# Cross-attention and spiking FFN on one core: another opening, scores ahead of projections, the row maximum ahead of the add to X, and the fourth Q in p_y

## The chip, the cores and the metric

The kernel runs on one core of a Trainium2 chip. The metric is the device time of one execution in microseconds (us), lower is better. Engines are named as in the profile: PE (TensorE), DVE (VectorE), ACT (ScalarE), POOL (GpSimd), SP (the queue that issues most DMAs).

## What is computed

Sixteen batches of 128 tokens, model width 256, 16 heads of 16, FFN width 1024, all in float32:

```
x = x + xattn(layernorm(x), ctx, ctx)       # softmax(Q K^T / 4) V, then w_o, with biases
y = square(relu(layernorm(x) @ W_fc.T)) @ W_proj.T
x = x + (spikes of 5 leaky steps driven by y) / 5
```

The spike count is a step function of y, so the kernel keeps float32 accuracy: every operand of a projection is split into a high part (float32r) and a rest, and a product takes three matmuls (high by high, high by rest, rest by high; L825, L826, L827).

## The kernel before, in words

Two batches make a group (GB = 2, 256 tokens), so there are G = 8 groups, 16 batches, and 64 quarters: a quarter is four heads of one batch. Every engine runs its own program, and all of them are written as one loop over a step number u, from -22 to 90. Each operation has a start step: at step u the quarter, batch or group whose start falls on u is handled. A group takes GQ = 8 steps. Within a step the operations of one engine stand in a fixed order, and each engine's queue is strictly in order, so the order of the text is the order of the queue. Semaphores tie the engines together.

The operations that matter here, with their names and the step of their first unit:

- `T_NORM1`, `T_XT` (-22, -20): ACT normalises x (`xn`), PE transposes it into the bank `p_t` (L834), ACT copies the high part `xt_hi`, DVE takes the rest `xt_lo`. `T_CTX` (-17): ACT copies `ctx_hi`, one step later POOL takes `ctx_lo` (L443).
- `T_QK` (Q at -13, K at -14) and `T_V` (-10): projections. K and V go to the one bank `p_mm`; Q of the first three groups (`FILL_GROUPS = 3`) goes to `p_y`, the bank that the FFN's second product uses later, and Q of the others to `p_mm` too. `mm_reader` is the semaphore of the last reader of `p_mm`; a new writer waits for it. Lists named `LEAD_...` bring single groups forward by so many steps.
- The first group keeps K and Q in float32 (`K_first`, and `Q_first`, which DVE fills in eight pieces of L699, two a step from step -9). The others have Q and K in three bf16 parts (`parts`), which SP stacks into the tiles `Q` and `K` by six DMAs each (L339 to L344, semaphores `stacked`).
- `T_S1` (-8): PE forms the scores of quarter i = u + 8 (L1014), two banks in turn (`p_s`, `p_g`) until the FFN starts at u = 18, one bank after that. `T_MAX` (-7): DVE takes the row maximum (L722). After four quarters, POOL splits the maximum into three bf16 parts in five small operations (`T_MSPLIT`, L431 to L435), PE transposes them (`T_MT`, L1055), ACT copies them out (`m_rows`), and SP's DMA (L322) puts them into three more rows of `Q`, beside which `K` has three rows of ones. So the transposed scores (`T_ST` = 0, L862, L866, L870) come out with the maximum subtracted.
- ACT takes the exponential, DVE or POOL the low half of it (`prob_lo`: L781 on DVE in quarters 0 and 2 of a batch, L422 on POOL in 1 and 3), PE multiplies by V (`T_PV` = 2), DVE sums and divides (`T_OEV` = 6, L708, L799), PE transposes (`T_OT` = 7), ACT and DVE split (`att_hi`, `att_lo` L727), PE multiplies by w_o (`T_OP` = 8) into `p_mm`, and DVE adds that to X (L715).
- The FFN runs from u = 18 on: `T_G` 18 to 24, `T_H` 21 to 27, then the spikes.
- Weights are split once: w_k and w_q before or at the first step, w_v at step -13 (ACT) and -12 (DVE), w_o at -2 and -1, w_fc in four slices from step -4. `statistics` and `aggregate` (DVE) and `deviation` (POOL) form mean and variance of X: for groups 0, 1, 2 and 3 together, and 4 to 7 together (statistics in two halves, one deviation).
- POOL writes the rows of ones of the three `K` buffers (L403): the first at the start, the others at steps -10 and -6. `warm(8)` (L844) are eight matmuls on the identity that compute nothing.

PE's queue in a step has this order: transposed scores, G, H, Q and K projections, V projection, transpose of the attention, the product of b_v and w_o (once, L971), the w_o product, transpose of xn2, warm, scores, PV, transpose of xn, transpose of the maximum.

## Time and profile before

| | |
|---|---|
| median of 3 runs | 265.6 us (264.51 to 267.2) |
| the profiled execution, its own time | 264.44 us |
| its span in the trace | 262.6 us |
| PE busy | 237.2 us (90%) |
| DVE busy | 188.2 us (72%) |
| ACT busy | 150.1 us (57%) |
| POOL busy | 134.3 us (51%) |
| mean granted TensorE clock | 0.991 |

The span is the profiled execution from its first to its last instruction; 1.84 us of its time lie around it. Busy shares are averages over a start, a stretch that fills the pipeline, a steady part with the FFN, and an end. The granted clock is told as a share of 2.4 GHz: 1.00 is 2.4 GHz, 0.50 is 1.2 GHz.

### The profile page before, as it was taken

The numbers are of one execution on the slowest core, as the hardware profiler recorded it, in microseconds if no ns is written. First come the engines' busy times: TensorE is split into PE (matmuls) and PEld (weight loads), VectorE is DVE, ScalarE is ACT, GpSimd is POOL, SyncE is SP. The second block draws the span as 40 slices with busy tenths as digits, with TensorE's granted clock in tenths as the row PEclk, the third lists the DMA queues.
The fourth block names the chain that finished last, engine by engine and source line by source line (L and its number), as shares of the span: only waits on it lengthen the run. The fifth ranks groups of instructions, "written<-read, shape, count | busy, mean of one in ns | idle before, by whom it ended". The sixth has DMA issues, their size and how long they took to land.

```text
span 262.6 us, 6268 instructions
## 1 busy us (share of the span) xinstructions
PE 237.2 (90%) x2388; PEld 220.5 (84%) x2388; DVE 188.2 (72%) x368; ACT 150.1 (57%) x294; POOL 134.3 (51%) x209
## 2 busy tenths in 40 slices
PE   6669789977779799999999999999899999999990
PEld 6569579976769799999999999999799999999980
DVE  5478877879597674768896889787969848753516
ACT  3654646546574857485748574757566566345430
POOL 6548537779568364636583658375545615020000
PEclk9979999999999999999999999999999999999998
DMA  6693605642341404130414040514010010010111
GB/s 201 190 349 101 171 15 177 151 122 79 85 109 38 121 25 123 43 100 25 122 42 142 22 122 2 146 32 113 2 42 4 0 44 0 2 41 0 44 40 40
DMA packets 22398, 21.19 MB, mean 81 GB/s; under 512 B 3040, under 2 KB 22112, under 8 KB 22368
## 3 DMA queue, kind: packets, MB, share of 16 engines
q1 hardware_dynamic: 22368, 20.79, 27.3%
q8 instruction: 19, 0.31, 0.5%
q14 instruction: 11, 0.09, 0.1%
HBM read 7.47 MB, written 2.10 MB: 36 GB/s over the span
## 4 chain that ended last, share of the span: by engine, by line
PE 74%; DVE 18%; issue 4%; ACT 2%; POOL 1%; POOLq 0%; DVEq 0%
PE p_y L907 19%; PE p_g L825 6%; PE p_mm L825 6%; PE p_g L826 5%; PE p_g L827 5%; PE p_mm L826 5%; PE p_mm L827 5%; PE p_s L1014 4%; PE p_st L870 4%; PE p_t L834 3%; DVE row_max L722 3%; PE p_o L1036 2%; PE p_st L866 2%; PE p_o L1038 2%; DVE prob L781 2%
## 5 line engine op out<-in xcount | busy, mean ns | idle before, releaser
L907 PE MATMUL p_y<-w_proj_raw,h_act 128*128 128x256 f32 x240 | 58.8, 384 | 0.0
L422 POOL TENSOR_TENSOR prob<-prob 128x512 f16<-128x512 f32 x32 | 38.7, 1208 | 37.8 <-ACT prob L506 37.8
L722 DVE TENSOR_REDUCE row_max<-p_s 128x4 f32<-128x512 f32 x52 | 35.6, 684 | 17.9 <-PE p_s L1014 17.2
L506 ACT ACTIVATE prob<-p_st 128x512 f32<-128x512 f32 x64 | 38.1, 595 | 16.4 <-PE p_st L866 8.3
L907 PEld LDWEIGHTS p_y<-w_proj_raw,h_act 128*128 128x128 f32 x240 | 43.2, 190 | 4.6
L825 PE MATMUL p_g<-x_hi,w_fc_hi 128*128 128x256 f32 x128 | 39.3, 307 | 0.0
L826 PE MATMUL p_g<-x_lo,w_fc_hi 128*128 128x256 f32 x128 | 36.1, 282 | 0.0
L827 PE MATMUL p_g<-x_hi,w_fc_lo 128*128 128x256 f32 x128 | 36.1, 282 | 0.0
L546 ACT ACTIVATE h_act<-p_g 128x512 f32<-128x512 f32 x32 | 19.0, 595 | 29.1 <-PE p_g L827 29.1
L781 DVE TENSOR_TENSOR prob<-prob 128x512 f16<-128x512 f32 x32 | 26.7, 834 | 0.0
L825 PEld LDWEIGHTS p_g<-x_hi,w_fc_hi 128*128 128x128 f32 x128 | 24.3, 190 | 0.3
L826 PEld LDWEIGHTS p_g<-x_lo,w_fc_hi 128*128 128x128 f32 x128 | 24.4, 191 | 0.1
L827 PEld LDWEIGHTS p_g<-x_hi,w_fc_lo 128*128 128x128 f32 x128 | 24.3, 190 | 0.0
L1036 PE MATMUL p_o<-V,prob 128*128 128x49 bf16 x256 | 22.0, 186 | 0.6 <-DVE att L708 0.5
L870 PE MATMUL p_st<-Q,K 99*128 99x128 bf16 x224 | 21.7, 219 | 0.3 <-ACT prob L506 0.3
L655 DVE SCALAR_TENSOR_TENSOR spikes<-y_in,spikes 128x512 f32<-128x512 f32 x28 | 21.6, 772 | 0.2
L1038 PE MATMUL p_o<-V,prob 128*128 128x49 bf16 x256 | 21.6, 184 | 0.0
L390 POOL TENSOR_SCALAR var_eps<-mean_var 128x2 f32<-128x2 f32 (+2 forms) x12 | 3.8, 313 | 33.5 <-DVE mean_var L788 27.7
L513 ACT ACTIVATE h_act<-h_act 128x512 f32<-128x512 f32 x32 | 20.0, 626 | 0.2
L715 DVE TENSOR_TENSOR X<-p_mm,X 128x256 f32<-128x256 f32 x16 | 6.8, 425 | 18.1 <-PE p_mm L827 18.1
L1014 PE MATMUL p_s<-K,Q 96*128 96x128 bf16 x192 | 18.8, 220 | 0.8 <-DVE row_max L722 0.8
L1036 PEld LDWEIGHTS p_o<-V,prob 128*128 128x128 bf16 x256 | 18.1, 97 | 1.3 <-DVE att L708 0.9
(131 smaller groups left out, 629.1 us busy)
## 6 DMA issues: line engine op xcount, KB each, us to landing
K<-parts SPq DMA_DIRECT2D x42, 128.0 KB, 2.4
Q<-parts SPq DMA_DIRECT2D x42, 128.0 KB, 2.4
ctx_raw<-ctx_t SPq DMA_DIRECT2D x8, 256.0 KB, 2.5
out<-X SPq DMA_DIRECT2D x7, 256.0 KB, 2.1
X<-x SPq DMA_DIRECT2D x1, 1024.0 KB, 7.4
w_fc_raw<-wfc_t SPq DMA_DIRECT2D x1, 1024.0 KB, 9.4
w_proj_raw<-wproj_t SPq DMA_DIRECT2D x1, 1024.0 KB, 8.3
X<-x SPq DMA_DIRECT2D x2, 256.0 KB, 3.6
```

Of the source, the lines that this page charges most:

```text
L422: nc.gpsimd.tensor_tensor(prob_lo[:, i % PB, :], prob[:, i % PB, :], prob_hi[:, i % PB, :], ALU.subtract).then_inc(plo_pool_done, 1)
L506: nc.scalar.activation(prob[:, i % PB, :], p_st[:, :], ACT.Exp, scale=SCALE).then_inc(exp_done, 1)
L722: nc.vector.tensor_reduce(row_max[:, n % 3, HQ * q:HQ * (q + 1)], scores(i), AX.X, ALU.max).then_inc(max_done, 1)
L781: nc.vector.tensor_tensor(prob_lo[:, i % PB, :], prob[:, i % PB, :], prob_hi[:, i % PB, :], ALU.subtract).then_inc(plo_done, 1)
L825: nc.tensor.matmul(dst, w[0], x[0], start=first, stop=False)
L826: nc.tensor.matmul(dst, w[0], x[1], start=False, stop=False)
L827: return nc.tensor.matmul(dst, w[1], x[0], start=False, stop=last)
L870: last = nc.tensor.matmul(p_st[:, S * h:S * (h + 1)], K[0:ROWS_M, g % QKB, HQ * q + h, toks], Q[0:ROWS_M, g % QKB, HQ * q + h, toks], star ...
L907: return nc.tensor.matmul(y_bank(g, k), h_act[:, buf, j, S * k:S * (k + 1)], W_raw["proj"][:, 2 * i + j, :], start=2 * i + j == 0 and (k = ...
L1014: last = nc.tensor.matmul(scores(i)[:, h, :], weights, moving, start=True, stop=True)
L1036: nc.tensor.matmul(p_heads[:, bank, h, :], prob_hi[:, i % PB, S * j:S * (j + 1)], v, start=True, stop=False)
L1038: last = nc.tensor.matmul(p_heads[:, bank, h, :], prob_lo[:, i % PB, S * j:S * (j + 1)], v, start=False, stop=True)
```

## The change

Four things, all of them in the order of operations. No arithmetic changes but where a piece of work runs.

1. The opening. w_v is split at step -15 on both engines (`T_WV`). The rows of ones of the second and third K buffer are copied from the first by two DMAs of SP, issued behind the loads of X and ahead of those of w_o and w_fc. x of the second and third group is normalised and transposed later or earlier (`LEAD_NORM`, `LEAD_XT`), the second group's Q goes to step -5 (from -6), its K stays at -7, its V goes to -4 (from -2). The second group's `ctx_lo` is taken by DVE, behind the first V rest. Statistics and deviation are formed group by group (seven times, at steps up to 31), the w_fc slices start at step 0 (from -4), the product of b_v and w_o is at step 1 (from -1), and the add of the bias to X two steps later. The first maximum's rows are sent by a DMA that ACT issues behind its own copy.
2. In steps -6 to 17 PE forms the scores right behind the transposed scores, ahead of the projections and all the rest. In the other steps their place stays.
3. On DVE the row maximum of a step stands ahead of the add to X of that step.
4. `FILL_GROUPS` is 4: the fourth group's Q goes to `p_y` as well.

```diff
-    T_V, T_XB = -10, 1
+    T_V, T_XB = -10, 3
-    LEAD_X, LEAD_QK = [0, -2], [0, 1]
-    T_STATS1, T_DEV1, T_ONES, T_WO = [-17, -9, 2, 5], [-15, -8, 6], [-10, -6], -2
-    T_FC, T_PROJ = -4, 1
+    LEAD_NORM, LEAD_XT, LEAD_V = [0, -5, -4], [0, -5, -4], [0, 2]
+    LEAD_QK, LEAD_V_C = [[0, 0], [0, 1]], [-2, 2]
+    T_STATS1, T_DEV1, T_WV, T_WO = [-17, -5, -1, 4, 12, 20, 28], [-15, -4, 0, 7, 15, 23, 31], -15, -2
+    STATS1_LOAD = [1, 2, 2, 3, 3, 3, 3]
+    T_FC, T_PROJ = 0, 1
-    FILL_GROUPS = 3
+    FILL_GROUPS, T_AHEAD = 4, -6
...
+            sp.wait_ge(k_ones_done, 1)
+            for b in range(1, QKB):
+                sp.dma_start(K[ROWS:ROWS_M, b, :, :], K[ROWS:ROWS_M, 0, :, :]).then_inc(k_ones_copied, 16)
...
                 g = group_at(u, T_CTX + 1)
-                if g is not None:
+                if g is not None and g != 1:
                     pool.wait_ge(ctx_hi_done, g + 1)
...
-                g = group_at(u, T_V + 3)
+                g = lead_at(u, T_V + 3, LEAD_V_C)
                 if g is not None:
                     pool.wait_ge(v_b, g + 1)
+                    if g == 0:
+                        pool.wait_ge(q_first_done, H8)
...
-                if u == T_ONES[0]:
-                    ones_of_k(1, (dev1_done, 2))
-                if u == T_ONES[1]:
-                    ones_of_k(2, (v_c, 1))
-                for i in range(len(DEV1)):
-                    if u == T_DEV1[i]:
-                        pool.wait_ge(aggr1_done, DEV1[i][1])
-                        deviation(0, DEV1[i][0], DEV1[i][1], dev1_done)
+                for g in range(1, G):
+                    if u == T_DEV1[g - 1]:
+                        pool.wait_ge(aggr1_done, GB * (g + 1))
+                        deviation(0, GB * g, GB * (g + 1), dev1_done)
...
                     copy(m_rows[:, n % 2, :], p_t_bf[0:PARTS * H, 0:S]).then_inc(mcopy_done, 1)
+                    if n == 0:
+                        act.wait_ge(mcopy_done, n + 1)
+                        act.dma_start(Q[ROWS:ROWS_M, 0, :, S * n:S * (n + 1)], m_rows[:, n % 2, :]).then_inc(mrow_in, 16)
...
-                if u == T_QK[0]:
+                if u == T_WV:
                     split_hi("v", 0)
...
                     nc.vector.tensor_tensor(v_rest[:, :, :].rearrange("p k (h d) -> p k h d", h=H), p_v,
                                             V[:, g % VB, :, :, 0:DH], ALU.subtract).then_inc(v_r, 1)
-                if u == T_WO + 2:
+                    if g == 0:
+                        dve.wait_ge(ctx_hi_done, 2)
+                        dve.wait_ge(v_done, 1)
+                        nc.vector.tensor_tensor(ctx_lo[:, :, :], ctx_raw[:, :, :], ctx_hi[:, :, :].bitcast(F32),
+                                                ALU.subtract).then_inc(ctx_lo_done, 1)
+                if u == T_WO + 4:
...
+            def scores_step(u):
+                i = quarter_at(u, T_S1)
+                if i is not None:
...
+                    if g and q == 0 and k == 0:
+                        for s in stacked:
+                            pe.wait_ge(s, 16 * BLOCKS * g)
+                    if i >= 2:
+                        pe.wait_ge(max_done, scores_read(i))
...
                     last.then_inc(st_done, 1)
+                if T_AHEAD <= u < T_G[0]:
+                    scores_step(u)
...
-                if u == T_WO + 1:
+                if u == T_WO + 3:
...
-                i = quarter_at(u, T_S1)
-                if i is not None:
...
+                if not T_AHEAD <= u < T_G[0]:
+                    scores_step(u)
```

On DVE, the block of `T_OP + 1` that adds to X stands behind the block of `T_MAX` instead of ahead of it.

## Rows read from the trace of the kernel before

**Rows 1.** Windows of the span: length, busy time of each engine, clock, DMA share, GB/s.

```profile
core 0: us, PE busy (x) PEld busy (x) DVE busy (x) ACT busy (x) POOL busy (x), PEclk, DMA share, GB/s
0.00:35.63 35.63, 26.16 (x210) 24.34 (x211) 24.36 (x52) 18.59 (x35) 20.24 (x33) 0.95 0.61 189
35.63:59.09 23.46, 21.96 (x268) 20.73 (x266) 18.34 (x42) 12.51 (x25) 17.75 (x29) 1.00 0.46 126
59.09:80.47 21.38, 16.44 (x238) 15.09 (x235) 15.89 (x32) 13.13 (x27) 15.22 (x24) 1.00 0.32 88
80.47:106.80 26.33, 24.78 (x278) 23.19 (x274) 18.15 (x36) 17.76 (x36) 15.96 (x25) 1.00 0.27 73
106.80:133.10 26.30, 26.16 (x272) 24.54 (x271) 19.52 (x39) 17.91 (x37) 14.74 (x24) 1.00 0.26 72
```

**Rows 2.** Timeline of PE, opening: start, duration, instruction, idle time before and its releaser.

```profile
14.20 0.38 PE L825 MATMUL p_mm<-w_v_hi,ctx_hi 128*128 128x256 f32 x1 [2.17 <-DVE w_v_lo L635]
...
19.57 0.38 PE L825 MATMUL p_mm<-ctx_hi,w_k_hi 128*128 128x256 f32 x1 [0.91 <-POOL ctx_lo L443]
...
29.59 0.22 PE L1055 MATMUL p_t<-ident_bf,m_parts 128*48 128x128 bf16 x1 [1.04 <-POOL m_parts L435]
...
33.80 1.10 PE L971 MATMUL p_mm<-Q,bias_v_wide 128*128 128x256 f32 x4 [1.47 <-DVE v_rest L735]
...
35.63 0.38 PE L862 MATMUL p_st<-Q,K 99*128 99x512 bf16 x1
...
40.66 0.36 PE L825 MATMUL p_mm<-ctx_hi,w_k_hi 128*128 128x256 f32 x1
```

**Rows 3.** Windows of one microsecond in the opening, columns as in rows 1.

```profile
15.00:16.00 1.00, 1.00 (x9) 1.00 (x8) 0.40 (x2) 0.00 (x0) 0.00 (x0) 0.75 1.08 383
...
18.00:19.00 1.00, 0.66 (x4) 0.36 (x2) 1.00 (x4) 0.65 (x2) 0.76 (x1) 0.54 0.94 373
```

**Rows 4.** Timeline of PE from 53 to 70 us.

```profile
53.71 0.20 PE L1036 MATMUL p_o<-V,prob 128*128 128x49 bf16 x1 [0.49 <-DVE att L708]
...
57.45 0.35 PE L825 MATMUL p_mm<-w_o_hi,att_hi 128*128 128x256 f32 x1 [0.96 <-issue]
...
64.68 0.36 PE L825 MATMUL p_mm<-xt_hi,w_q_hi 128*128 128x256 f32 x1 [1.72 <-DVE qk_rest L752]
...
68.84 0.36 PE L825 MATMUL p_mm<-w_o_hi,att_hi 128*128 128x256 f32 x1 [1.62 <-DVE qk_rest L752]
```

**Rows 5.** Timeline of ACT, opening.

```profile
8.91 0.60 ACT L485 ACTIVATE xt_hi<-p_t 128x512 fp32r<-128x512 f32 x1 [0.29 <-PE p_t L834]
...
12.06 0.84 ACT L561 ACTIVATE qk_rest<-p_y,bias_qk 128x256 f32<-128x256 f32 x2 [0.65 <-PE p_y L827]
```

**Rows 6.** Timeline of DVE, opening.

```profile
14.06 1.35 DVE L699 TENSOR_SCALAR Q_first<-qk_rest,of_head 128x512 f32<-128x512 f32 x2
...
21.51 0.68 DVE L722 TENSOR_REDUCE row_max<-p_s 128x4 f32<-128x512 f32 x1
...
26.66 0.68 DVE L722 TENSOR_REDUCE row_max<-p_g 128x4 f32<-128x512 f32 x1
```

**Rows 7.** Timeline of POOL, opening.

```profile
12.93 1.80 POOL L403 MEMSET K<- 3x2048 f32 x1
...
28.75 0.74 POOL L435 TENSOR_TENSOR m_parts<-m_rest,m_parts 128x16 bf16<-128x16 f32 x1
29.45 1.16 POOL L465 TENSOR_TENSOR parts<-qk_rest,parts 128x512 bf16<-128x512 f32 x1
```

**Rows 8.** Timeline of SP's queue: DMA issues.

```profile
27.93 3.85 SPq L344 DMA_DIRECT2D Q<-parts  x6
31.82 8.93 SPq L322 DMA_DIRECT2D Q<-m_rows  x2
```

**Rows 9.** The tile parts, from 20 to 40 us: from a DMA's issue to landing.

```profile
DMA to landing us min/median/max: 2.3/2.4/2.5
```

**Rows 10.** All instructions of line 781: duration in ns, least, median, greatest.

```profile
L781 DVE TENSOR_TENSOR prob<-prob x32: 730/744/1321, 38.2 to 221.0; 128x512 f16<-128x512 f32 x32
```

More of the change, by code:

```diff
@@ L709, in _ @@
                                             AX.X, ALU.add).then_inc(o_read, 1)
-                n = batch_at(u, T_OP + 1)
-                if n is not None:
-                    dve.wait_ge(o_done, n + 1)
-                    dve.wait_ge(xb_done, n // GB + 1)
-                    nc.vector.tensor_tensor(X[:, n, :], p_mm[:, 0:D], X[:, n, :], ALU.add).then_inc(x1_done, 1)
                 i = quarter_at(u, T_MAX)
@@ L723, in _ @@
                                             AX.X, ALU.max).then_inc(max_done, 1)
+                n = batch_at(u, T_OP + 1)
+                if n is not None:
+                    dve.wait_ge(o_done, n + 1)
+                    dve.wait_ge(xb_done, n // GB + 1)
+                    nc.vector.tensor_tensor(X[:, n, :], p_mm[:, 0:D], X[:, n, :], ALU.add).then_inc(x1_done, 1)
                 n = batch_at(u, T_OT + 1)
@@ L788, in _ @@
                     nc.vector.bn_aggr(mean_var[:, 1, n, :], stats[:, 1, n, :]).then_inc(aggr2_done, 1)
-                for i in range(len(STATS1)):
-                    if u == T_STATS1[i]:
-                        dve.wait_ge(x_in[(1, 2, 3, 3)[i]], 16)
-                        statistics(*STATS1[i])
-                        if i != 2:
-                            aggregate(*DEV1[min(i, 2)])
+                for g in range(1, G):
+                    if u == T_STATS1[g - 1]:
+                        dve.wait_ge(x_in[STATS1_LOAD[g - 1]], 16)
+                        statistics(GB * g, GB * (g + 1))
+                        aggregate(GB * g, GB * (g + 1))
                 n = batch_at(u, T_OEV)
@@ L844, in warm @@
                     nc.tensor.matmul(p_o[:, 0, HB * VW:512], ident_bf[:, :], ident_bf[:, 0:512 - HB * VW], start=True, stop=True)
+            def scores_step(u):
+                i = quarter_at(u, T_S1)
+                if i is not None:
+                    n, q = divmod(i, NQ)
+                    g, k = divmod(n, GB)
+                    toks = slice(S * k, S * (k + 1))
+                    if i < NQ:
+                        pe.wait_ge(k_first_done, C)
+                        pe.wait_ge(q_first_done, HQ // C * (i + 1))
+                    if g and q == 0 and k == 0:
[3 more added lines that the diff above has]
+                        pe.wait_ge(max_done, scores_read(i))
+                    for h in range(HQ):
+                        h8, m = divmod(HQ * q + h, C)
+                        if g == 0:
+                            weights, moving = Q_first[:, h8, m, toks], K_first[:, m, toks]
+                        else:
+                            weights, moving = (a[0:ROWS, g % QKB, HQ * q + h, toks] for a in (Q, K))
+                        last = nc.tensor.matmul(scores(i)[:, h, :], weights, moving, start=True, stop=True)
+                    last.then_inc(s_done, 1)
             for u in QUARTERS:
@@ L991, in _ @@
                     t_reader = (xt2_lo, g + 1)
-                i = quarter_at(u, T_S1)
-                if i is not None:
-                    n, q = divmod(i, NQ)
-                    g, k = divmod(n, GB)
-                    toks = slice(S * k, S * (k + 1))
-                    if g and u < T_G[0] and not any(group_at(u, t) is not None for t in (*T_QK, T_V)):
-                        warm(WARM)
-                    if i < NQ:
-                        pe.wait_ge(k_first_done, C)
-                        pe.wait_ge(q_first_done, HQ // C * (i + 1))
-                    if g and q == 0 and k == 0:
-                        for s in stacked:
-                            pe.wait_ge(s, 16 * BLOCKS * g)
-                    if i >= 2:
-                        pe.wait_ge(max_done, scores_read(i))
-                    for h in range(HQ):
-                        h8, m = divmod(HQ * q + h, C)
-                        if g == 0:
-                            weights, moving = Q_first[:, h8, m, toks], K_first[:, m, toks]
-                        else:
-                            weights, moving = (a[0:ROWS, g % QKB, HQ * q + h, toks] for a in (Q, K))
-                        last = nc.tensor.matmul(scores(i)[:, h, :], weights, moving, start=True, stop=True)
-                    last.then_inc(s_done, 1)
+                g = quarter_at(u, T_S1)
+                g = None if g is None else g // GQ
+                if g and u < T_G[0] and not any(group_at(u, t) is not None for t in (*T_QK, T_V)):
+                    warm(WARM)
+                if not T_AHEAD <= u < T_G[0]:
+                    scores_step(u)
                 i = quarter_at(u, T_PV)
```

54 lines of the change are left out of this document (27 added, 27 removed).

## The prediction

> **What bounds the kernel now.** I read the windows first. From 106.80 us on PE is busy in 26.16 of 26.30 us per group [rows 1]: the steady part is PE's own work, and the change adds and removes none there. So whatever is gained must come from PE's idle time ahead of it, and it is kept to the end, because the steady part follows PE. That idle time is 35.63 - 26.16 = 9.5 us up to the first transposed scores (step 0), 23.46 - 21.96 = 1.5 in the next stretch (steps 0 to 8), 21.38 - 16.44 = 4.9 in the next (steps 9 to 16), and 26.33 - 24.78 = 1.55 from there to 106.80 [rows 1]. Beside it, PE ran at half clock (1.2 GHz) for about 3.1 us between 15.5 and 18.6, behind the stretch in which it had stood for 2.17 us [rows 2, 3]; that cost about 1.5 us. The timeline of PE then names each wait, and the timelines of ACT, DVE, POOL and SP what was late behind it.
>
> **The opening up to the second maximum.** I walk it step by step, with durations from rows. A DVE operation on 512 columns is booked at 0.60 to 0.69 (its row, less the overlap with the next).
>
> w_v: ACT is free when it has copied xt_hi (8.91 + 0.60) [rows 5]; the high part then takes 9.4 to 10.0, DVE's part follows the statistics and ends near 11.8. V of the first group no longer waits until 14.20 [rows 2] but follows Q at 11.9 and ends at 13.55. This by itself frees 2.17 us of PE, but the next thing PE needs is Q_first, whose raw copy ends at 12.90 [rows 5]. The first pair of pieces took 1.35 us [rows 6], so it ends at 14.3 and the first scores can run from 14.35. From then on DVE sets the pace: four pairs of pieces (4 x 1.35), the V rest (0.6), ctx_lo (0.7) and the first two maxima (2 x 0.6). The second group's ctx_lo on DVE ends near 15.6, so its K projection starts there and not at 19.57 [rows 2]. The first maximum comes at 18.1 instead of 21.51, the fourth at 24.3 instead of 26.66 [rows 6]. Half of the 3.4 us are lost again, because the rest of K, xt_lo, and now the two statistics of the third group (1.0) stand between.
>
> POOL has lost two memsets of 1.80 us [rows 7]. It idled before the first of them, so that gives nothing by itself, but the second stood ahead of the split. The split starts behind the fourth maximum, at 24.3, and takes about 2.0, so it ends near 26.4 instead of 28.75 + 0.74 = 29.5 [rows 7]. PE transposes at 26.9, ACT's copy ends at 27.4. Before, the row DMA was queued on SP behind six DMAs of Q (27.93 + 3.85) and went out at 31.82 [rows 8]; now ACT issues it at 27.45. Its landing has no row; the nearest is 2.3 to 2.5 [rows 9], so it is in at 29.9. ACT's issue occupies ACT for an unknown time. SP's took under 1 us and I take 0.75; from below 0.4, and it delays V's low copy and the third group's xn, which have a microsecond to spare. So step 0 can start at 29.9 instead of 35.63 [rows 2].
>
> Now the added wait: in step 0 the scores of the second group stand right behind the first transposed scores, and they wait for the stacked Q. POOL's third part of Q comes behind the split (26.4) and the third group's deviation (about 1.6), takes 1.16 [rows 7] and ends at 29.2; SP issues it at once, and it lands at 31.6 [rows 9]. So those scores run at 31.7, and everything of PE is queued behind them; 0.7 us stand idle. Then come warm, the third group's transpose, the second step, and the product of b_v and w_o (1.10, which had been done before at 33.80 [rows 2]). The third group's K, with the same work behind it in both kernels, starts near 37.2 instead of 40.66 [rows 2]: **3.5 us**. The two copies of ones hold w_o and w_fc up by two issues, about 1 us; both are used ten microseconds after they land, so nothing. The w_fc slices put 4 x 0.6 us on DVE in steps 1 to 4, where PE has 11.4 us of work and DVE 9.6 in all (all their operations counted at durations like those above): nothing.
>
> **Steps 3 to 9.** PV of the second batch waited 0.49 us for DVE's reduction [rows 4], which stood behind four statistics and eight aggregates; two groups of those now lie in the steady part, where DVE is busy in 19.52 of 26.30 [rows 1]. I take **0.5**. The first w_o product waited 0.96 [rows 4] for att_lo. PE now has the scores (0.24) to do ahead of it, and DVE has its maximum earlier: **0.8**.
>
> **Steps 10 to 16.** Q of the fourth group waited 1.72 us for the rest of K to leave p_mm [rows 4]. In p_y it waits for Q of the third group only, which was read long before: **1.7**. The next w_o product waited 1.62 for the rest of that same Q in p_mm [rows 4]. Its reader is gone too, but att_lo is not there yet: transpose, ACT's copy, a maximum and att_lo itself come to about 0.45 after PE is ready. **1.2**. Of the 4.9 us of idle there, 1.6 are smaller waits for DVE and ACT; I take **0.4** of them.
>
> **The reserve.** In this stretch DVE was busy 15.89 of 21.38 us [rows 1], and two statistics and two aggregates (0.95) come on top: 16.8. PE's own work is 16.4. With the waits above gone, PE would pass it in about 18. DVE would be busy 93% of that, and a queue that full doesn't hand over each result at the moment it is wanted. I take **1.0** off.
>
> From step 18 on the order is as before. The row maximum ahead of the add to X makes that add later by 0.6 at most, where p_mm isn't wanted for two steps; 0.
>
> Sum: 3.5 + 0.5 + 0.8 + 1.7 + 1.2 + 0.4 - 1.0 = 7.1. The span becomes 262.6 - 7.1 = 255.5, and with the 1.84 around it the time is 257.3. That is made against 264.44, the profiled execution's own time; the median of the runs is 265.6, 1.2 higher.
>
> **The rivals.** *A, DVE and POOL get in each other's way.* The half of prob on DVE takes 730 ns at best and 1321 at worst [rows 10], and the long ones stand where POOL works at the same time. If the closer packing made all nine in the filling stretch as long as the longest, each would cost 0.58 more than the median, 9 x 0.58 = 5.2 in all, of which I count 1.0 as there already: 4.2, time 261.5. For it: both engines would be busy over 80% of the stretch. Against it: the median is 744, within 14 ns of the best. The Trainium skill (SBUF — State Buffer, "SBUF: two separate sides") says that VectorE and GpSimd take a shared port pair as an exclusive lock for a whole instruction; by that rule ctx_lo on DVE, with its two operands in SBUF, would hold POOL up and not only spare it. The spread in the row agrees with such a lock.
>
> *B, the clock falls again.* PE still stands idle in the opening in pieces of 0.1 to 1 us. If it is again granted half clock for 3 us, 1.5 are lost, and the Q DMA lands up to 0.8 later with it: 257.3 + 2.3 = 259.6. For it: the slow stretch did not begin at the wait but after it [rows 3]. Against it: the longest wait is gone.
>
> *C, slower: the scores at the head of the queue.* Each scores step waits for the maximum of the quarter two before. Before the change that wait was covered by a projection or a transpose; now, in the 18 steps from 0 to 17, all of them are queued behind it. If DVE is one maximum (0.6) late each time, that is 18 x 0.6 = 10.8 us, against the gain without reserve of 8.1: 264.4 + 2.7 = 267.1. It decides from 8.1 / 18 = 0.45 us a step. Against it: the maximum that is waited for is the first thing of the step before on DVE, so it has about one step (2 us) of slack.
>
> *D, the gain is given back.* If the steady part, or the 80.47 to 106.80 stretch with its 1.55 idle [rows 1], is not only PE's, because the POOL and ACT work of the FFN comes due earlier while SP's loads of w_fc and w_proj do not: 262 to 264.
>
> **How the numbers follow.** My forecast 0.56; A 0.14; B 0.15; C 0.05; D 0.10. Under the forecast the time lies between 254.5 (the reserve isn't needed, all 1.6 of small waits go) and 260. With A and B it reaches 261.5. D and C lie outside, and with them the best of the forecast; range 254.0 to 261.8. About 1% is what a measurement of this kernel can tell from no change, here 2.7 us: faster means below 262.9. Forecast, A and B are faster nearly always (0.83 with a little of D), D mostly within 1% (0.11), C slower, with a small rest (0.06).
>
> **What would show it.** In the profile of the changed kernel: V of the first group at 11.9 with no wait for w_v_lo; the first maximum near 18 and the first transposed scores near 30; the first scores with bf16 operands near 31.7, waiting for DMAs; K of the third group near 37.2; no wait of Q for the rest of K between 55 and 65; the first G product of the FFN near 75 us; group periods of 26.3 after that. The prediction is wrong if PE waits for row_max at the scores by over 0.2 in most steps (C), if prob on DVE has a mean over 1.1 us in the filling stretch (A), or if the clock shows 0.5 before 30 us (B).

## The result, and the profile after

Median of 20 runs 262.95 us (261.33 to 266.82), against 265.64 (264.22 to 267.77) of before; ratio 0.990, 95% interval 0.987 to 0.992. The change makes the kernel 1.0% faster. The forecast was 257.3, 3% faster, with a range of 254.0 to 261.8: the time lies outside it.

The medians are of all runs; the ratios leave out executions over 1.5% above the fastest of their kernel, here two, one of them the profiled one (266.82 us). The forecast started from the profiled execution of before, 264.44, which lies 1.2 us under the median of before; so 1.2 of the 5.65 us between 257.3 and 262.95 is the choice of the start. From the median the same sum gives 258.5, and the range, moved by as much, would end at 263.0, at the measured time.

The 20 runs of the changed kernel differ by 5.5 us, and the time goes with the mean granted clock: 261.33 and 261.71 us at 0.993, 264.2 to 264.5 at 0.983, 266.82 at 0.977 (correlation -0.88). The profiled execution is the last of these, span 265.0 us; its rows show more of the half clock than most runs have. e5 and e6 below differ from the changed kernel in one place each, and their traces (260.2 and 261.9 us) serve beside it.

The transposed scores of step u are a clock for where PE is. Their start in the traces of before, after, and four of the experiments told below, and the difference to before (worked out from the starts of L870 and its like):

```
step   before    after          e5           e7           e9          e10
  0     35.63    29.85 -5.8    29.37 -6.3   29.64 -6.0   28.88 -6.8  28.69 -6.9
  2     39.62    38.68 -0.9    34.52 -5.1   34.78 -4.8   34.03 -5.6  33.84 -5.8
  6     50.27    50.31  0.0    46.20 -4.1   46.43 -3.8   46.32 -4.0  45.75 -4.5
  8     56.11    55.56 -0.6    51.44 -4.7   51.67 -4.4   51.56 -4.6  50.99 -5.1
  9     59.09    59.09  0.0    54.95 -4.1   53.97 -5.1   53.85 -5.2  53.28 -5.8
 13     70.96    68.21 -2.8    63.94 -7.0   63.05 -7.9   63.16 -7.8  62.59 -8.4
 16     77.39    74.78 -2.6    70.56 -6.8   69.63 -7.8   69.74 -7.7  69.17 -8.2
 17     80.47    79.85 -0.6    76.73 -3.7   72.47 -8.0   72.58 -7.9  72.02 -8.5
 18     82.11    82.12  0.0    79.00 -3.1   74.27 -7.8   74.39 -7.7  73.82 -8.3
 42    160.84   160.85  0.0   157.74 -3.1  153.01 -7.8  153.15 -7.7 150.69 -10.2
 62    218.05   220.41 +2.4   215.62 -2.4  212.58 -5.5  211.02 -7.0 208.58 -9.5
```

So the changed kernel loses its lead in three places: in steps 0 to 2 (in this execution: e5 to e10 pass them without a loss of this size), in steps 8 and 16, and behind step 44. The windows of the changed kernel, same columns as in rows 1:

```profile
0.00:29.85 29.85, 24.06 (x201) 22.57 (x202) 21.50 (x49) 16.48 (x31) 14.98 (x31) 1.00 0.82 226
29.85:59.09 29.24, 26.27 (x275) 24.49 (x275) 20.34 (x37) 14.62 (x30) 17.15 (x32) 0.88 0.37 103
59.09:79.85 20.76, 17.00 (x237) 15.64 (x233) 17.56 (x37) 12.99 (x27) 16.33 (x28) 0.97 0.33 92
```

The stretches are those of [rows 1], cut at the same steps. The opening has come down from 35.63 to 29.85 us; the next stretch has grown from 23.46 to 29.24, with a mean clock of 0.88. DVE in the third is busy 17.56 of 20.76, 85%. The timeline of PE names the waits that remain, with the first scores and the second group's K at its head:

```profile
14.08 1.13 PE L873 MATMUL p_s<-K_first,Q_first 128*128 128x128 f32 x8 [0.58 <-DVE Q_first L699]
15.54 0.38 PE L830 MATMUL p_mm<-ctx_hi,w_k_hi 128*128 128x256 f32 x1 [0.33 <-DVE ctx_lo L741]
...
29.85 0.39 PE L894 MATMUL p_st<-Q,K 99*128 99x512 bf16 x1 [2.02 <-DMA Q<-m_rows]
31.92 0.61 PE L873 MATMUL p_s<-K,Q 96*128 96x128 bf16 x4 [0.58 <-DMA Q<-parts]
...
57.45 0.40 PE L873 MATMUL p_s<-K,Q 96*128 96x128 bf16 x4 [1.51 <-DMA Q<-parts]
...
66.28 0.39 PE L830 MATMUL p_mm<-w_o_hi,att_hi 128*128 128x256 f32 x1 [0.67 <-DVE att_lo L727]
...
77.20 0.40 PE L873 MATMUL p_s<-K,Q 96*128 96x128 bf16 x4 [2.04 <-DMA Q<-parts]
...
190.40 0.40 PE L873 MATMUL p_s<-K,Q 96*128 96x128 bf16 x4 [1.47 <-DVE row_max L716]
...
212.91 0.20 PE L1052 MATMUL p_o<-V,prob 128*128 128x49 bf16 x1 [1.14 <-DVE att L708]
```

Against [rows 2 and 4]: the waits for w_v_lo, for the bias product and for the fourth group's qk_rest are gone. In their place stand a wait of 2.02 for the first maximum's rows, three waits of the scores for the stacked Q (0.58, 1.51, 2.04 at steps 0, 8 and 16), and two late waits for DVE. The traces of e5 and e6 have those of steps 8 and 16 too (1.49 and 1.98, 1.47 and 1.92), but none at step 0. The clock behind the wait of 2.02 ahead of step 0, in windows of 1 us:

```profile
30.00:31.00 1.00, 1.00 (x9) 0.97 (x8) 0.77 (x2) 0.00 (x0) 0.14 (x1) 0.90 0.07 24
31.00:32.00 1.00, 0.41 (x4) 0.12 (x3) 0.00 (x0) 0.60 (x1) 0.75 (x4) 0.50 0.09 27
...
37.00:38.00 1.00, 1.00 (x5) 0.69 (x4) 0.48 (x1) 0.00 (x0) 0.96 (x1) 0.69 0.00 0
38.00:39.00 1.00, 1.00 (x12) 0.81 (x11) 0.42 (x1) 0.22 (x2) 0.31 (x2) 1.00 0.00 0
```

PE ran at 1.2 GHz from about 30.8 to 37.6 us (half the clock, as in [rows 3] before), busy nearly all the time. Steps 0 and 1 took 8.83 us, against 5.15 in e5, e6 and e7; 0.58 of the difference is the wait for the stacked Q, the other 3.1 are the half clock. From 31 to 41 us the eleven experiments below that have the new opening are all at full clock. So this stretch belongs to this execution and is no fixed part of the change. A second stretch at 0.50 follows the wait at step 16, from 78.6 to 82.0 us.

Why the stacked Q is late is on SP's queue:

```profile
50.72 0.75 SPq L326 DMA_DIRECT2D Q<-m_rows  x1
51.82 3.78 SPq L348 DMA_DIRECT2D Q<-parts  x6
...
70.50 0.75 SPq L326 DMA_DIRECT2D Q<-m_rows  x1
71.35 3.80 SPq L348 DMA_DIRECT2D Q<-parts  x6
```

At steps 5 and 13 the rows of a maximum stand ahead of the six DMAs of Q. The rows wait for ACT's copy, which waits for PE's transpose at the end of the same step. Only then do six issues of 0.63 us go out, and the last lands 2.4 us behind its issue: 71.35 + 3.80 - 0.63 + 2.4 = 76.9, and the scores start at 77.20.

### The profile page after: what moved, and what is told of

Same layout as the page of the kernel before. It is cut to its first block, busy times and chain, and to the rows that moved or that the text cites. A ratio compares the mean times of both kernels' runs of the same rounds, so it can differ in the third digit from the quotient of the medians.

```text
span 265.0 us, 6284 instructions
## 1 busy us (share of the span) xinstructions
PE 240.8 (91%) x2388; PEld 223.9 (84%) x2388; DVE 190.9 (72%) x369; ACT 150.0 (57%) x294; POOL 132.5 (50%) x222
## 4 chain that ended last, share of the span: by engine, by line
PE 67%; DVE 17%; DMA 4%; issue 3%; SPq 3%; ACT 3%; POOL 2%; POOLq 0%; DVEq 0%; ACTq 0%
PE p_y L941 18%; PE p_mm L830 5%; PE p_g L830 5%; PE p_g L831 5%; PE p_g L832 4%; PE p_mm L831 4%; PE p_mm L832 4%; PE p_s L873 4%; PE p_st L902 4%; DMA Q<-parts 4%; DVE row_max L716 3%; PE p_t L839 2%; DVE qk_rest L758 2%; SPq L348 2%; PE p_o L1052 2%
## 5 line engine op out<-in xcount | busy, mean ns | idle before, releaser
L423 POOL TENSOR_TENSOR prob<-prob 128x512 f16<-128x512 f32 x32 | 37.3, 1167 | 44.4 <-ACT prob L503 44.3
L716 DVE TENSOR_REDUCE row_max<-p_s 128x4 f32<-128x512 f32 x52 | 35.6, 684 | 32.0 <-PE p_s L873 29.9
L787 DVE TENSOR_TENSOR prob<-prob 128x512 f16<-128x512 f32 x32 | 27.7, 866 | 0.0
L1052 PE MATMUL p_o<-V,prob 128*128 128x49 bf16 x256 | 22.3, 187 | 1.4 <-DVE att L708 1.1
L1054 PE MATMUL p_o<-V,prob 128*128 128x49 bf16 x256 | 21.9, 185 | 0.0
L394 POOL TENSOR_SCALAR var_eps<-mean_var 128x2 f32<-128x2 f32 x16 | 5.4, 335 | 31.6 <-DVE mean_var L794 27.0
L873 PEld LDWEIGHTS p_s<-K,Q 96*128 96x128 bf16 x192 | 13.5, 99 | 8.5 <-DMA Q<-parts 4.8
```

The source lines that it names most:

```text
L423: nc.gpsimd.tensor_tensor(prob_lo[:, i % PB, :], prob[:, i % PB, :], prob_hi[:, i % PB, :], ALU.subtract).then_inc(plo_pool_done, 1)
L716: nc.vector.tensor_reduce(row_max[:, n % 3, HQ * q:HQ * (q + 1)], scores(i), AX.X, ALU.max).then_inc(max_done, 1)
L787: nc.vector.tensor_tensor(prob_lo[:, i % PB, :], prob[:, i % PB, :], prob_hi[:, i % PB, :], ALU.subtract).then_inc(plo_done, 1)
L873: last = nc.tensor.matmul(scores(i)[:, h, :], weights, moving, start=True, stop=True)
L1052: nc.tensor.matmul(p_heads[:, bank, h, :], prob_hi[:, i % PB, S * j:S * (j + 1)], v, start=True, stop=False)
L1054: last = nc.tensor.matmul(p_heads[:, bank, h, :], prob_lo[:, i % PB, S * j:S * (j + 1)], v, start=False, stop=True)
```

## The experiments

All times are medians against runs of before on the same chip. The chip differs between groups of experiments, so two versions are compared by their ratios to before, each with its 95% interval. Theory S, in the expectations, says that the lead is lost at the scores of the third and fourth group, which wait for the stacked Q; theory H, that an idle PE lets the clock fall.

### One part of the change at a time

**e1, the opening alone**: scores, maximum and FILL_GROUPS as before.

```diff
-    FILL_GROUPS, T_AHEAD = 4, -6
+    FILL_GROUPS, T_AHEAD = 3, T_G[0]
...
```

The part of the edit that is left out puts DVE's add to X back ahead of the row maximum, as in e6.

> The new opening alone (w_v early, ones by DMA, group-wise statistics, all the leads, the first maximum's rows by ACT), with the scores, the maximum and the fourth Q as before. Theory S (the lead of the opening is lost at the scores of the third and fourth group, which wait for the stacked Q, sent by SP behind the maximum's rows): the opening gains some 5 us at step 0, but they are gone at step 9; total within 1.5 us of before. Theory H (the wait of 2 us ahead of step 0 makes the clock fall, and that eats the gain): the clock shows 0.5 for 5 to 6 us after step 0, worth 2.5 to 3 us; total 1 to 2 us faster than before. The prediction's sum gave 3.5 us faster.

Measured: 266.12 us, ratio 1.004 (1.001 to 1.007). The lead at step 3 is 5.0 us, and it is gone at step 13 (71.67 against 70.96). The trace has reasons that I had not on the list. The first is on DVE and PE at steps 4 and 5 (first block: DVE; second block: PE, with the waits of the second reason too):

```profile
40.44 1.52 DVE L635 TENSOR_TENSOR w_fc_lo<-w_fc_raw,w_fc_hi 128x512 fp32r<-128x512 f32 x1
...
44.20 1.64 DVE L635 TENSOR_TENSOR w_fc_lo<-w_fc_raw,w_fc_hi 128x512 fp32r<-128x512 f32 x1
```
```profile
47.19 0.22 PE L1071 MATMUL p_t<-ident_bf,m_parts 128*48 128x128 bf16 x1 [2.00 <-DVE xt_lo L776]
...
63.28 0.36 PE L830 MATMUL p_mm<-xt_hi,w_q_hi 128*128 128x256 f32 x1 [2.56 <-DVE qk_rest L758]
67.96 0.55 PE L830 MATMUL p_mm<-w_o_hi,att_hi 128*128 128x256 f32 x1 [1.23 <-DVE qk_rest L758]
```

Two of the four slices of w_fc took 1.52 and 1.64 us here (before: 0.68 each). Each began 0.06 to 0.15 us behind an operation of POOL (its half of prob at 40.29, its part of Q at 44.14). The xt_lo behind them is late, PE waits 2.00 us, and the clock is at 0.50 right behind that (48 to 50 us). The second is p_mm: with Q still in it, the waits of [rows 4] come back, 2.56 and 1.23 us for 1.72 and 1.62, and with them another stretch at half clock. So the lead of the opening was lost to DVE and to p_mm; the stacked Q has no wait in this trace. From step 44 to step 62 another 1.9 us go (1.53 behind before at step 42, 3.45 at step 62): the moved bias add, which e1 contains (see e5). Theory S fails for this kernel. Theory H fails as it was stated: behind the wait ahead of step 0, here 0.66, the clock stays at 1.00. The half clock came behind other waits (mean clock of the runs 0.972 to 0.992).

**e2, the scores ahead alone**, in the kernel before: `scores_step` is the old block of the scores, made a function that is called in one of two places.

```diff
-    FILL_GROUPS = 3
+    FILL_GROUPS, T_AHEAD = 3, -6
...
+                if T_AHEAD <= u < T_G[0]:
+                    scores_step(u)
...
+                if not T_AHEAD <= u < T_G[0]:
+                    scores_step(u)
```

> Before, with the scores of steps -6 to 17 behind the transposed scores, and nothing else. Theory S: the scores of the third and fourth group now wait for the stacked Q at the head of PE's queue (about 1.5 and 2 us), where a w_o product and a transpose stood ahead of them; 0 to 3 us slower. Rival C of the prediction (waits for row_max in each step): PE waits for row_max by 0.3 or more in most steps. The prediction's view: 0.5 to 1 us faster.

Measured: 267.05, ratio 1.007 (1.004 to 1.009). PE leads by 1.1 to 1.5 us until step 16, then:

```profile
56.36 0.40 PE L868 MATMUL p_s<-K,Q 96*128 96x128 bf16 x4 [1.34 <-DMA Q<-parts]
...
78.15 0.61 PE L868 MATMUL p_s<-K,Q 96*128 96x128 bf16 x4 [1.89 <-DMA Q<-parts]
```
```profile
78.00:86.00 8.00, 7.85 (x71) 7.61 (x72) 4.70 (x10) 2.06 (x4) 4.88 (x6) 0.61 0.01 2
```

The wait at step 16 costs its 1.89, and the window behind it shows the clock at 0.61 over 8 us: 6.2 us at half clock. Between steps 16 and 18 the kernel goes from 1.5 us ahead to 2.2 behind. Theory S holds: moving the scores forward within their step is enough to make these waits, in a kernel that is hardly faster. Rival C of the prediction falls: before 90 us the longest wait of PE for row_max is 0.26.

**e3, the fourth Q alone.**

```diff
-    FILL_GROUPS = 3
+    FILL_GROUPS = 4
```

> Before, with Q of the fourth group in p_y, and nothing else. The prediction's terms: 1.7 + 1.2 = 2.9 us faster. Theory S: these 2.9 us come between step 10 and 13, ahead of the scores of the fourth group at step 16, whose stacked Q lands some 2 us after PE could be there; so the gain is 0.5 to 1.5 us, the rest is given back in a wait for DMA Q<-parts.

Measured: 262.27, ratio 0.988 (0.985 to 0.991), that is 2.6 us in step 10 to 13 (from 0.65 behind to 1.99 ahead), and nothing is given back: with the scores in their old place behind the w_o product and warm, the stacked Q lands in time. The prediction's 2.9 was right; the expectation taken from theory S was wrong. This one line alone gives as much as the whole change; the intervals don't tell the two apart.

**e4, the maximum ahead alone**: the add to X moves from ahead of the maximum to behind it.

```diff
-                n = batch_at(u, T_OP + 1)
-                if n is not None:
-                    dve.wait_ge(o_done, n + 1)
-                    dve.wait_ge(xb_done, n // GB + 1)
-                    nc.vector.tensor_tensor(X[:, n, :], p_mm[:, 0:D], X[:, n, :], ALU.add).then_inc(x1_done, 1)
...
+                n = batch_at(u, T_OP + 1)
+                if n is not None:
+                    dve.wait_ge(o_done, n + 1)
+                    dve.wait_ge(xb_done, n // GB + 1)
+                    nc.vector.tensor_tensor(X[:, n, :], p_mm[:, 0:D], X[:, n, :], ALU.add).then_inc(x1_done, 1)
```

> Before, with DVE's row maximum ahead of the add to X, and nothing else. The prediction took it at 0. Theory M (the add is late now behind a maximum that waits for scores, and with it the statistics and the division of the next batch; in the late part PE waits for DVE): 0.5 to 2 us slower, with waits of PE for att or row_max of over 1 us behind 170 us.

Measured: 268.09, ratio 1.010 (1.006 to 1.014). The size was expected, the place was not. There is next to no loss behind 170 us (0.3 us by step 62); it falls at steps 10 to 12. The add follows the maximum, and DVE's half of prob follows the add, so that it starts while POOL is busy:

```profile
60.54 0.41 DVE L723 TENSOR_TENSOR X<-p_mm,X 128x256 f32<-128x256 f32 x1
60.87 1.67 DVE L781 TENSOR_TENSOR prob<-prob 128x512 f16<-128x512 f32 x1
```
```profile
64.09 0.20 PE L1036 MATMUL p_o<-V,prob 128*128 128x49 bf16 x1 [0.78 <-DVE att L708]
66.49 0.36 PE L825 MATMUL p_mm<-xt_hi,w_q_hi 128*128 128x256 f32 x1 [1.80 <-DVE qk_rest L752]
```

In before the same operation, at 59.76, took 0.88. PE gets a wait of 0.78 that it did not have, then the old one for qk_rest of 1.8, and right behind the second of them the clock falls (0.50 from 67 to 70 us). The prediction had set this edit at 0.

### The two losses mended

**e5, the bias add back to step 1** for all groups but the first.

```diff
-                g = group_at(u, T_XB)
+                g = lead_at(u, T_XB, [0] + [2] * (G - 1))
```

> The changed kernel with POOL's add of the bias to X back at step 1 for all groups but the first. Theory X (at step 3 that add stands right behind POOL's half of prob, so that POOL holds DVE up for 2.8 us in one piece; DVE's prob takes 1.5 us and the spikes 1.2 there, against 0.76 and 0.97, and PE waits behind 170 us): the waits for row_max (1.5 at 190 us), att (1.1 at 213) and qk_rest (0.5 at 171) shrink to the 0.8 of before, 1.5 to 2.4 us faster than the changed kernel (ratio to before 0.981 to 0.984). Rival (the waits in the late part come from the maximum ahead of the add to X): no difference to the changed kernel.

Measured: 261.67, ratio 0.984 (0.979 to 0.989), against 0.990 (0.987 to 0.992) of the changed kernel; by the times alone the difference is not clear of the noise. In the table above the loss between steps 42 and 62 shrinks from 2.4 us to 0.7, and this repeats: 2.4 in the changed kernel, e7, e8 and e13, 1.9 in e1 and e6, where the add to X comes first, and 0.7 in e5, e9, e10, e11, e14 and e16, which have the bias add at step 1. The operations around step 49 follow in four blocks: POOL and DVE in the changed kernel, then POOL and DVE in e9, which has this mend:

```profile
185.46 1.05 POOL L423 TENSOR_TENSOR prob<-prob 128x512 f16<-128x512 f32 x1 [0.60 <-ACT prob L503]
186.46 1.76 POOL L461 TENSOR_TENSOR X<-X,bias_o 128x512 f32<-128x512 f32 x1
```
```profile
185.96 1.16 DVE L787 TENSOR_TENSOR prob<-prob 128x512 f16<-128x512 f32 x1
...
187.55 1.22 DVE L655 SCALAR_TENSOR_TENSOR spikes<-y_in,spikes 128x512 f32<-128x512 f32 x1
```
```profile
177.09 1.27 POOL L462 TENSOR_TENSOR X<-X,bias_o 128x512 f32<-128x512 f32 x1
178.33 1.52 POOL L424 TENSOR_TENSOR prob<-prob 128x512 f16<-128x512 f32 x1
```
```profile
178.26 0.73 DVE L789 TENSOR_TENSOR prob<-prob 128x512 f16<-128x512 f32 x1
...
179.43 0.97 DVE L657 SCALAR_TENSOR_TENSOR spikes<-y_in,spikes 128x512 f32<-128x512 f32 x1
```

I read this as the order in which they meet. At step 3 the add runs behind POOL's half of prob, and two DVE operations stretch; at step 1 it is all but over when DVE starts its half (178.36 and 178.26), DVE's half takes 0.73, and POOL's half is the one that is long (1.52 for 1.05), where it has time. Theory X holds.

**e6, the add first again** in the changed kernel (e4's edit undone).

> The changed kernel with DVE's add to X ahead of the row maximum again. By its effect alone (the maximum ahead made before 1% slower) 2.6 us faster than the changed kernel. Rival (with Q of the fourth group in p_y nobody is late behind that add any more, the loss was in the wait of the fourth group's Q for p_mm and in the half clock behind it): within 0.7 us of the changed kernel.

Measured: 262.48, ratio 0.987 (0.983 to 0.991), against 0.990; less than 1 us. The rival holds: in the whole change the place of the maximum hardly matters. The reason given for it, that Q has left p_mm, was not tried by itself.

**e7, the rows of the first eight batches by ACT.**

```diff
+    ACT_ROWS = 8
...
-                if n:
+                if n is not None and n >= ACT_ROWS:
...
-                    if n == 0:
+                    if n < ACT_ROWS:
                         act.wait_ge(mcopy_done, n + 1)
-                        act.dma_start(Q[ROWS:ROWS_M, 0, :, S * n:S * (n + 1)], m_rows[:, n % 2, :]).then_inc(mrow_in, 16)
+                        act.dma_start(Q[ROWS:ROWS_M, (n // GB) % QKB, :, S * (n % GB):S * (n % GB + 1)],
+                                      m_rows[:, n % 2, :]).then_inc(mrow_in, 16)
```

> The changed kernel with the first eight batches' rows of the maximum sent by ACT and not by SP, so that the stacked Q of the third and fourth group are not queued behind them. Theory S: the waits of the scores for DMA Q<-parts at steps 8 and 16 (1.5 and 2.0 us) go to under 0.5, and with the second the stretch at half clock behind it; 2 to 4 us faster than the changed kernel. Against it stands ACT's time for each issue (1.34 us for the first one), which may delay the exponential: up to 1 us back.

Measured: 259.00, ratio 0.975 (0.971 to 0.978); the six runs lie within 1.3 us, and their clock is 0.992 to 0.997. SP's queue and PE:

```profile
45.31 3.94 SPq L349 DMA_DIRECT2D Q<-parts  x6
...
64.32 4.04 SPq L349 DMA_DIRECT2D Q<-parts  x6
```
```profile
70.18 0.40 PE L875 MATMUL p_s<-K,Q 96*128 96x128 bf16 x4 [0.17 <-DMA Q<-parts]
```

No wait is left at step 8, 0.17 at step 16, and the lead of 7.9 us at step 13 passes into the steady part whole. Behind step 16 no half clock follows. That is 4 us (0.975 against 0.990, intervals apart) from the order in SP's queue, with the half clock that its wait brought. Theory S holds for the changed kernel.

**e12, the same edit in the kernel before**, as a control.

> Control for theory S: the kernel before with the first eight batches' rows by ACT and nothing else. Before, no scores waited for the stacked Q, so freeing SP's queue gives nothing: ratio 0.997 to 1.003. If it is much faster, the gain of that mend is not in the wait for the Q parts.

Measured: 266.50, ratio 1.005 (1.002 to 1.008). Nothing gained, 0.5% lost. The ratio lies just above the expected 0.997 to 1.003. In this kernel the early Q parts buy nothing, as no scores wait for them. Where the 0.5% come from stays open: the trace is 0.8 us behind at step 0 (a wait for v_rest of 2.10 for 1.47) and keeps exactly that to step 62, and e3 and e4, whose opening is that of before, are 0.65 and 0.78 behind at step 0 too.

**e9, both mends; e10, both with FILL_GROUPS = 5; e11, both with the add first.**

> The changed kernel with both mends: the rows of the maximum by ACT, and POOL's bias add at step 1 for all groups but the first. If the two losses are apart (one at steps 8 and 16, one behind step 44), their gains add: 3.9 us and 1.3 to 1.9 us under the changed kernel, a span near 255.5 and a ratio to before of 0.967 to 0.969. That is also the prediction's sum. Rival (they are the same slack): 0.973.

> As the one before, with FILL_GROUPS = 5, so that the fifth group's Q (step 19) goes to p_y too. The wait of 1.33 us for the rest of K in p_mm, left in all traces, goes: 1.3 us faster than with four. Rival: the FFN's second product at step 21 then waits for DVE's rest of that Q, and gives the same time back: within 0.3 us.

> As the first of these, with DVE's add to X ahead of the row maximum again. With the fourth Q out of p_mm and the Q parts early, the place of the add hardly matters: within 0.7 us of it. If the maximum ahead costs by itself as it did in before (1%): 2 us faster.

Measured: e9 257.43, ratio 0.970 (0.967 to 0.974), span 255.6; e10 255.39, ratio 0.963 (0.959 to 0.966); e11 257.31, ratio 0.970 (0.966 to 0.973). The mends add up: e7's loss behind step 44, from -7.8 to -5.5, is -7.7 to -7.0 in e9. The fifth Q gives 2.0 us by the medians and 1.9 by the trace, more than its wait of 1.33 and the expected 1.3: 1.5 us between steps 18 and 20, 0.4 at step 21 (from -9.8 to -10.2); the rival fell, the FFN's product has no new wait. e11 shows no effect of the add. e10 is the fastest version that I found, 3.7% under before, and by the two ratios 2.7% under the changed kernel.

### The clock

**e8, a filler ahead of step 0; e13, fillers ahead of the scores that wait for the stacked Q; e16, e8's filler in e10, with 24 in place of 32.**

```diff
+                    if i == 0:
+                        warm(32)
                     if q == 0:
                         pe.wait_ge(mrow_in, 16 * (n + 1))
```
```diff
+                    if g in (1, 2, 3) and q == 0 and k == 0:
+                        warm(24)
                     if g and q == 0 and k == 0:
                         for s in stacked:
```

> The changed kernel with 32 more matmuls on the identity (some 1.7 us) in the wait ahead of the first transposed scores. Theory H (that wait of 2.0 us makes the clock fall to half for 5 to 6 us behind it): the granted clock stays at 1.00 from 30 to 38 us, the third group's K starts near 37.3, as predicted, instead of 40. What of these 2.8 us reaches the end depends on theory S: since the scores of the third group wait for the stacked Q, under 1 us is expected to be left, unless the Q parts come earlier too.

> The changed kernel with 24 matmuls on the identity (1.2 us) ahead of the scores that wait for the stacked Q, at steps 0, 8 and 16, where PE stands idle by 0.6, 1.5 and 2.0 us. They change no wait's end (at step 0 they add 0.6). Theory H (the idle stretch lets the clock fall, and that costs as much again): mean granted clock over 0.99 and 1.5 us faster than the changed kernel. Rival (the clock is no part of it, as e8 would have it): same time as the changed kernel or 0.6 slower.

> The best version with 24 matmuls on the identity ahead of step 0. There the wait for the rows is 0.6 to 1.8 us, and the granted clock of its runs was 0.991 to 0.997. Theory H: clock 0.995 or more in all runs, 0 to 0.7 us faster. Rival (they delay step 0 when the wait is short): 0.5 to 1 us slower.

A filler is a run of `warm` matmuls, which compute nothing and keep PE busy. Measured: e8 266.02 (263.14 to 267.67), ratio 0.998 (0.994 to 1.002); e13 264.89, ratio 0.998 (0.995 to 1.001); e16 255.61, ratio 0.963 (0.960 to 0.967). e13 did what it was made for: the clock of its runs is 0.993 in the median (the changed kernel: 0.986), and these windows of its trace, at the waits and behind them, are all at full clock:

```profile
30.00:38.00 8.00, 8.00 (x92) 7.54 (x92) 5.99 (x10) 4.05 (x8) 6.08 (x12) 1.00 0.01 4
54.00:62.00 8.00, 6.33 (x98) 5.97 (x95) 5.25 (x10) 2.61 (x7) 5.40 (x8) 1.00 0.16 48
75.00:83.00 8.00, 6.43 (x83) 6.32 (x83) 4.84 (x10) 2.67 (x5) 6.81 (x10) 1.00 0.10 28
```

Yet it is slower than the changed kernel by 0.8%. The filler was not free: in e5 to e7 the scores at step 0 do not wait at all, so it only delays them; step 1 began at 32.84 instead of 31.58 (e5) and step 8 is 1.24 us later. A second loss is not that delay itself: at step 8 the wait was 1.67 with the filler already in front of it, because SP's six issues took 5.26 us for 3.78 in e5, and at step 16 one of the six DMAs took 3.4 us to land, for 2.5 at most in e5. Why they were slower is open. In e8 step 8 is no later than in e6 (51.84 and 51.85), but its six issues took 4.52 us and its wait was 2.14 for 1.47; its clock was lower (0.978 in the median). In e16 the trace is 0.5 us behind e10 at step 0 and 0.7 at step 62, the ratio is the same, and the clock of its runs (0.992 to 0.997) is that of e10 (0.991 to 0.997) and not 0.995 or more in all of them, as theory H wanted; the rival's delay is in the trace and too small to be seen in the ratio. So in e13, with the waits filled, the clock was higher and the time longer. That idle time at the waits brings the half clock is borne out best at step 16: the five traces with a wait of 1.9 to 2.1 us there (the changed kernel, e2, e5, e6, e8) all have a stretch at 0.50 at its end or behind it; e13, with the filler ahead of the wait, has none, and neither have e7, e9, e10, e11, e14 and e16, where the wait is short or gone. At step 0 it is not so: waits of 1.57 to 1.82 us in e5 to e7 brought none. How much the changed kernel would gain by the clock alone stays open, since the filler moved the waits.

### What the parts are worth in the end

**e14, e10 with the scores behind again; e15, the kernel before with FILL_GROUPS = 5.**

> The best version so far (rows by ACT, bias add early, fifth Q in p_y) with the scores back behind the projections and the rest. The prediction valued scores ahead at 0.5 to 1 us in the filling stretch: 0.5 to 1 us slower than the best. If the scores ahead are what lets DVE start early in the opening too: 2 us slower. Rival: same time, and this part of the change was worth nothing.

> The kernel before with FILL_GROUPS = 5 and nothing else: the fourth and the fifth Q in p_y. The fourth alone gave 2 to 2.6 us, the fifth 2.0 to 2.4 in the changed kernel (1.3 by its wait): 4 us faster than before, ratio 0.983 to 0.986. The rest to 0.963 is then what the opening, the scores ahead and the two mends give together, some 5 to 6 us.

Measured: e14 256.59, ratio 0.968 (0.964 to 0.972); e15 260.17, ratio 0.981 (0.976 to 0.985). So with the queues mended the scores ahead are worth 1.2 us and not a loss as in e2 (the intervals of e10 and e14, from two chips, just overlap). That is between the expected 0.5 to 1 and 2. What they are worth in the changed kernel itself, with SP's queue as it is, was not run and stays open. And 5.1 of e10's 10 us come from one number (expected: 4), the opening and all the rest give the other 5.

## Why the prediction was wrong

**The opening: right in its mechanism, and too low.** Forecast and trace: first scores 14.35 and 14.08, second group's K 15.6 and 15.54, step 0 at 29.9 and 29.85, the first bf16 scores 31.7 and 31.92. The lead at step 2 is 5.1, 4.8 and 5.6 us in e5, e7 and e9, against a forecast of 3.5, and the third group's K starts at 35.9 to 36.3 in e5 to e9, not 37.2 (40.00 in the profiled execution, behind its half clock). Two of the agreements are luck. ACT issued the rows at 25.91, not 27.45, since DVE was ahead of my walk; its first DMA took 1.34 us to issue, not 0.75, and the rows were there 3.9 us behind its start, not 2.4. And the last of the six DMAs of Q was issued at 27.1, not 29.2; that the scores ran at 31.92 is due to a landing of 4.8 us in this one execution. In e5, with 3.4 at most, they ran at 30.49 and did not wait for it.

**The step of the prediction that failed: "Steps 3 to 9" and "Steps 10 to 16" gave the waits that go, and not the one that comes next.** The prediction found the new wait for the stacked Q at step 0 and walked it down to 0.2 us. It then wrote that "the steady part follows PE" and counted gains at steps 8 to 16 off [rows 4] alone. The same wait stands at the head of PE's queue at steps 8 and 16. At step 16 of before (first two lines) the last DMA of Q was issued at 77.2 and landed at about 79.6, with the scores at 80.03, 2.6 us behind the start of the step (77.39). So the slack was 0.4 us, and the change moved the scores forward by over 2 us within the step. The last two lines are e3's:

```profile
74.04 3.81 SPq L344 DMA_DIRECT2D Q<-parts  x6
80.03 0.39 PE L1014 MATMUL p_s<-K,Q 96*128 96x128 bf16 x4
```
```profile
72.04 3.80 SPq L344 DMA_DIRECT2D Q<-parts  x6
78.03 0.39 PE L1014 MATMUL p_s<-K,Q 96*128 96x128 bf16 x4
```

There PE is 2.0 us earlier, the stacked Q is 2.0 us earlier with it, since its chain (SP's rows at step 13, their copy, their transpose) starts at PE, and the slack is the same. It is the new place of the scores that meets the DMA, and not the faster kernel. It cost 1.5 + 2.0 us of waiting and half clock behind; e7 removes it and gives 4.0 us (0.975 against 0.990).

**A part priced at nothing: the bias add.** The front of the change moves it by two steps for all groups, and the prediction never named it. It costs 1.7 us in the traces (a loss of 2.4 against 0.7), all of it behind step 44; the ratios give 1.5 (e5 against the changed kernel) and 1.1 (e9 against e7), each pair with overlapping intervals. With it falls the prediction's premise that a lead is kept to the end because the steady part follows PE: DVE, held up by POOL, made PE wait there too.

**Rival A was a mechanism of the result, at a seventh of its price.** It was given for the nine halves of prob in the filling stretch, 4.2 us. There they took 925 ns on average, against 855 before: 9 x 0.07 = 0.6 us. What it missed is where else two such operations meet: w_fc_lo (1.64 us in e1), DVE's prob in e4 (1.67), the spikes behind step 44. The rule of the Trainium skill that stood beside it (SBUF — State Buffer, "SBUF: two separate sides"), an exclusive lock for a whole instruction, fits these rows to within 0.2 us: e4's 1.67 us from 60.87 is 0.73 behind what was left of a POOL operation that ended at 61.93, and where DVE comes first (e9) POOL's takes 1.52 and not 1.04.

**Rival B (the clock) happened, in varying places.** I put it before 30 us; it came behind the waits at step 0 or at step 16, and with it the 5.5 us between runs. 1.5 us was too small: the stretch at step 0 cost 3.1 us, and one at step 16 cost 2.7 (from the scores to step 18 6.1 us in e5 and e6, 3.4 in e13). The stretch before, too, is 3.4 us by [rows 3] and not 3.1.

**Rival D (the gain is given back) names 262 to 264, and the time fell there.** Its mechanism, work of the FFN that comes due before its weights, is not what the traces show: from step 18 to step 42 the lead doesn't move (7.84 and 7.83 us in e7). The number is met by the stacked Q and the bias add; that the steady part isn't only PE's is true behind step 44 alone.

**The other terms.** Fourth Q: 1.7 + 1.2 = 2.9 forecast, 2.6 measured alone (e3), 2.8 in e7 between steps 9 and 13. From there to step 18, 0.4 - 1.0 = -0.6: -0.1 in e7. Steps 3 to 9 gave 0.3 and not 1.3, because of a new wait of 0.87 for xt_lo behind w_fc_lo at step 5. Maximum ahead at 0: right within the change (e6, e11), wrong alone (e4). Rival C: no. The sum itself, 255.5 of span and 257.3 us, is what e9 has (255.6 and 257.43), in part because an opening that was better by 1.5 to 2 made up for the steps 3 to 9 and a rest of the late loss; that agreement is luck in its parts.

**Slips in the working.** The lower end under the forecast, 254.5, doesn't follow from its reasons: no reserve and all of the small waits give 257.3 - 1.0 - 1.2 = 255.1. And from 3.4 us of lead at the first maximum to 2.4 at the fourth a third is lost, not half. Neither changes the verdict.

## What to carry to other kernels

When an edit moves work forward in an engine's queue, go through every wait of that work over the whole stretch and ask for each one that is now hidden by how much it is hidden; if the move is longer than the slack, the rest is a new wait. A kernel that is faster as a whole need not meet it, if the chain behind the wait moves along (e3). A DMA queue is an engine with an order of its own: a small transfer that waits for a late result holds up the six ready ones behind it. And if an edit moves an operation in every iteration of a loop, price it in the steady part too, by what will then run beside it.

## What the runs showed of the hardware

- A wait of PE of some 2 us (step 16 of the changed kernel, e2, e5, e6 and e8; step 5 of e1), or two waits of 0.8 and 1.8 close together (e4), was followed by 3.4 to 6.8 us at half clock (1.2 GHz); the longer stretches cost 2.7 to 3.1 us more than the wait. Waits of 1.57 to 1.82 us at step 0 of e5 to e7 were not. The changed kernel, with such waits, spreads by 5.5 us between 20 runs; e7, without those of steps 8 and 16, by 1.3 in six.
- DVE's operations with two operands in SBUF took up to 2.4 times their time beside POOL: w_fc_lo 0.68 and 1.64 us (e1), prob 0.73 and 1.67 (e4). In these rows the engine that started first was not held up.
- The first DMA that ACT issued took 1.34 us on its queue; later ones 0.73 to 0.76 (e7).
- The DMAs of Q's parts took 2.3 to 2.5 us from issue to landing at step 13 in e5, but single ones 3.4 (e13, step 13) and 4.8 (the changed kernel, ahead of step 0).
